# Level 0 of the scores written as a product with an fp32 mask, in a chunked recurrence with a mixture of experts behind it

### Which function is being tuned?

```python
# x: (8, 1024, 128) fp32; H = 2 heads of 64
h = layernorm(x) * (1 + ca) + sa
# r, k, v, w from h and the h of the token before
def step(S, inputs):
    rt, kt, vt, wt = inputs
    kv = kt[..., :, None] * vt[..., None, :]
    y = einsum('bhi,bhij->bhj', rt, S + u[None, :, :, None] * kv)
    S = wt[..., :, None] * S + kv
    return (S, y)
...
x = x + ga * (yn @ W_o)
h = layernorm(x) * (1 + cb) + sb
x = x + gb * ffn(h)      # 8 experts, top 2, capacity 2560
```

### What was edited?

A second mask of ones and zeros in fp32 is made once, by a copy of the byte mask of level 0. At level 0 the scores in PSUM are multiplied with it, and the product is written to the same elements of A as before. Where the mask is zero the product writes a zero, and the copy left what was there; those elements are written by later levels of the same tile, or are zero. The levels 1 to 6 stay as they are.

```diff
@@ build
+        pair_mask = sb("pair_mask", [P, TILE])
@@ make_masks, once
                 dve.wait_ge(S["masks_ready"], 1)
+                v.tensor_copy(pair_mask[:, :], level_mask[:, 0, :]).then_inc(S["masks_ready"], 1)
+                dve.wait_ge(S["masks_ready"], 2)
@@ mid of VectorE, for each tile and level
                 last.then_inc(S["r_scaled"], 1)
                 second = halves(A[:, p, :, :, :].rearrange("p c h t -> p (c h t)"), h)[:, :, 1, :]
-                v.copy_predicated(second, level_mask[:, lv, :], scores[(lv + p) % 2][:, :]).then_inc(S["a_copied"], 1)
+                if lv == 0:
+                    v.tensor_tensor(second, scores[p][:, :], pair_mask[:, :], ALU.mult).then_inc(S["a_copied"], 1)
+                else:
+                    v.copy_predicated(second, level_mask[:, lv, :], scores[(lv + p) % 2][:, :]).then_inc(S["a_copied"], 1)
```

### What does the profiler show before the change?

How to read it: one execution, slowest core, us unless ns; L and a number is a source line. 1 busy time by engine, 2 the same in 40 slices (tenths; PEclk the granted TensorE clock), 3 DMA queues, 4 the chain that set the end, 5 groups by cost and what they waited for, 6 DMA issues and landing times. The chain is left out here.

```text
span 959.7 us, 16200 instructions
## 1 busy us (share of the span) xinstructions
PE 775.7 (81%) x4687; PEld 578.3 (60%) x4687; DVE 629.3 (66%) x2345; ACT 344.8 (36%) x711; POOL 600.3 (63%) x869
## 2 busy tenths in 40 slices
PE   3889988988988898878988621999999999999500
PEld 1456777656755775667668520677777777777400
DVE  1888998898888988988898523343334433443157
ACT  2433444543453445334532220344333433343100
POOL 5234668877787778778776666155555555555544
PEclk9989999999999999999897555899999999999855
DMA  4894000000000000000000001332323223221098
GB/s 135 314 419 169 1 9 21 18 15 18 20 18 14 17 20 18 14 18 20 18 15 18 24 23 59 79 87 61 89 72 79 81 79 88 79 68 53 27 276 249
DMA packets 75509, 69.69 MB, mean 73 GB/s; under 512 B 8878, under 2 KB 67105, under 8 KB 74418
## 3 DMA queue, kind: packets, MB, share of 16 engines
q1 hardware_dynamic: 57778, 47.69, 16.0%
q0 software_dynamic: 9216, 17.07, 5.5%
q10 hardware_dynamic: 8448, 4.20, 1.5%
HBM read 28.48 MB, written 42.53 MB: 74 GB/s over the span
## 5 line engine op out<-in xcount | busy, mean ns | idle before, releaser
L504 POOL DMA_INDIRECT back<-yo,dest x160 | 156.3, 977 | 59.3 <-issue 59.3
L632 ACT ACTIVATE hid<-bank,b_now 128x512 f32<-128x512 f32 x160 | 109.8, 687 | 179.0 <-PE bank L839 178.4
L847 PEld LDWEIGHTS bank<-w2s,hid 128*128 128x128 f32 x1280 | 149.1, 192 | 18.6 <-issue 18.6
L491 POOL DMA_INDIRECT sent<-pay,slot x128 | 133.8, 1045 | 36.1 <-issue 34.3
L735 PE MATMUL scores<-R,K 128*128 128x128 f32 x896 | 134.6, 298 | 22.0 <-issue 14.3
L735 PEld LDWEIGHTS scores<-R,K 128*128 128x128 f32 x896 | 120.0, 205 | 49.0 <-issue 32.4
L847 PE MATMUL bank<-w2s,hid 128*128 128x128 f32 x1280 | 149.2, 275 | 0.0
L839 PE MATMUL bank<-gotT,w1s 128*128 128x512 f32 x320 | 146.2, 600 | 0.1
L1110 DVE TENSOR_TENSOR yo<-bank,b_rep 128x512 f32<-128x512 f32 x40 | 27.7, 692 | 174.8 <-PE bank L847 169.4
L448 POOL TENSOR_TENSOR K<-K,total 128x256 f32<-128x256 f32 x96 | 73.4, 764 | 63.8 <-PE scores L735 63.7
L995 DVE COPY_PREDICATED A<-level_mask,scores 128x512 f32<-128x512 uint8 x112 | 99.0, 884 | 3.5
(11 more groups left out here) (183 smaller groups left out, 1439.6 us busy)
## 6 DMA issues: line engine op xcount, KB each, us to landing
sent<-hid SPq DMA_DIRECT2D x8, 1320.0 KB, 18.7
got<-sent SPq DMA_DIRECT2D x40, 264.0 KB, 2.9
back<-hid SPq DMA_DIRECT2D x8, 1024.0 KB, 19.6
hid<-back SPq DMA_DIRECT2D x32, 256.0 KB, 4.7
x_all<-in_attn_query_dram SPq DMA_DIRECT2D x16, 256.0 KB, 2.8
out_dram<-x_all ACTq DMA_DIRECT2D x16, 256.0 KB, 4.5
back<-yo,dest POOLq DMA_INDIRECT x160
w1s<-in_ffn_w_dram SPq DMA_DIRECT2D x8, 256.0 KB, 2.8
```

The lines of the kernel that those rows point to most:

```text
L491: g.indirect_dma_start(out=sent[:, :], out_offset=bass.IndirectOffsetOnAxis(ap=slot[:, q, k:k + 1], axis=0), in_=pay[:, q, k // TOPK, :], ...
L504: g.indirect_dma_start(out=back[:, :], out_offset=bass.IndirectOffsetOnAxis(ap=dest[:, i % FT, j:j + 1], axis=0), in_=yo[:, q, j, :], in_o ...
L632: a.activation(hid[:, i % 2, f, :], bank[f][:, :], ACT.Gelu_apprx_tanh, bias=b1_now[:, half, f:f + 1]).then_inc(S["gelu_ready"], 1)
L847: last = m.matmul(bank[4 + q][:, j * C:(j + 1) * C], hid[:, q, f, j * P:(j + 1) * P], w2s[:, buf, f, :], start=(f == 0), stop=(f == FB - 1))
```

### How long did it take before?

| | |
|---|---|
| median of 3 runs | 957.35 us (953.16 to 958.35) |
| the profiled execution | 961.45 us, span 959.7 us |
| VectorE busy | 629.3 us (66%) |
| TensorE matmul busy | 775.7 us (81%) |
| GpSimd busy | 600.3 us (63%) |
| masked copies into A (112) | 99.0 us, 884 ns each |
| scaling of R by the totals (192) | 86.7 us, 452 ns each |

### What did the forecast say?

In the attention stage VectorE was taken as tightest, busy 28.3 of 32 us per tile, with TensorE close behind at 28.2. The sum was 957.4 - 0.75 x 9.3 + 0.7 = 951 us, range 945.5 to 957.

### Faster or slower?

Run time stayed within half a per cent, down by 0.45%.

| | before | after |
|---|---|---|
| median, same chips | 956.46 us (14 runs, 951.20 to 959.71) | 951.42 us (14 runs, 948.55 to 957.42) |
| ratio | | 0.9955, 95% interval 0.9936 to 0.9975 |
| profiled execution | 961.45 us, span 959.7 us | 957.42 us, span 955.7 us |
| VectorE busy | 629.3 us | 617.3 us |
| TensorE matmul busy | 775.7 us | 778.2 us |

By the ratio the kernel is 4.3 us faster (2.4 to 6.1 us); the two medians alone say 5.0. Each profiled execution is as slow as the slowest of its kernel's timed runs or slower, so they are read here for durations and waits, and not for the size of the gain.

What follows compares the result with a forecast made beforehand.

Steps and rivals of the forecast that it cites:

- The instruction's own saving: Level 0 on VectorE: a masked copy of 1.30 us becomes a product of 0.70 to 0.75 us, 0.58 us less per tile.
- Durations taken for time on the path: Attention stage, VectorE: 0.58 us less in each of 16 tiles, 9.3 us in all.
- The price of the mask: Copying the mask, done once, gives back about 0.7 us of the saving.
- The share that reaches the end: Attention stage: three quarters of the 9.3 us counts, as the saving turns into a wait where TensorE is later.
- the likeliest class: Whole kernel: faster by over 0.5%, chance 0.66, against 0.28 for within 0.5% and 0.06 for slower by over 0.5%.
- What the forecast said of the place of the loss: Behind the level 0 copy VectorE goes on without a wait in most tiles; the saving is lost where TensorE is later.
- The forecast's own rival: Level 0 product held up by GpSimd to 2.1 us, kernel near 970 us; slower by over 0.5% had chance 0.06.

### Why was the prediction right in its range and too high in its gain?

**The instruction's own saving: right.** The forecast was that the masked copy at level 0 is slow because it writes in pieces of one or two elements, 1.30 us against 0.70 us from level 2 on, and that a product, which reads one operand from PSUM and one from SBUF, takes 0.70 to 0.75 us. It took 0.692 us in all 16 tiles. VectorE had 9.8 us less to do, where 9.3 was forecast. The section on the TRN2 errata in "VectorE: DVE Perf Modes" of the Trainium skill gives (N + 151) / 0.96 ns for an fp32 tensor_tensor, which is 691 ns for 512 elements; the trace agrees with 692.

**Durations taken for time on the path: a little high.** The forecast multiplied the difference of durations by 16. But where VectorE doesn't wait, the next instruction started 1.11 us after the start of the masked copy, before its 1.30 us were over, and 0.60 us after the start of the product. That is 0.51 us per tile, some 8 us in all as an estimate.

**The price of the mask: a little high.** 0.7 us was taken, the copy took 0.43 us once.

**The share that reaches the end: wrong in size.** The forecast took three quarters of the saving, because TensorE is nearly as busy as VectorE; no row stood behind the three quarters. 4.3 of 9.8 us arrived (2.4 to 6.1), less than half. The gain forecast was 6.3 us. That the time of 951 us forecast lies so close to the 951.4 us measured is in part luck: the kernel before ran at 956.5 us in the same comparison and not at 957.4, which hides part of the missing gain. And the likeliest class, faster by over 0.5%, missed narrowly: the ratio is 0.9955, so 0.45% faster.

**What the forecast said of the place of the loss: its step failed.** It said that VectorE goes on behind the copy without a wait in most tiles, "so the saving is on its path". The first half is true: the next instruction waited for TensorE in three of fifteen tiles before and in four after. The second doesn't follow from it, as VectorE can come too early at a later instruction as well. The next instruction, the residual add, needs TensorE's output projection, which stands in TensorE's queue behind the matmuls for V and the transposes of K and needs nothing from the copy. In a tile that starts at 380 us in both traces the wait ahead of the residual add went from 0.88 to 1.51 us, by just the 0.63 us saved. From 125 to 500 us the wait for this projection went from 1.8 to 4.4 us, and the wait for the scores, mostly further on in the tile and ahead of the scaling of R, from 6.7 to 8.2 us.

**The main cause, stated outright.** The kernel is faster because the level 0 write takes 0.69 us and not 1.30 us on VectorE. It is faster by less than half of that because, for the most part, VectorE then waits for TensorE instead, which is nearly as busy: from 125 to 500 us these waits grew by 4.3 us in the two profiled executions. Another 1.8 us or so was never on the path, as the end of the masked copy lay under the next instruction. Two measurements show that the length of the step counts in one direction and no longer in the other. With the product made twice the kernel took 964.5 us, 13 us more than the changed kernel (some 7 us of it from the added work; idle time of 5.7 us without a releaser came with it). With the product cut to 16 of its 512 columns, which saves another 8.3 us of VectorE, it took 953.1 us, no less than the changed kernel's 951.4.

Which of TensorE's works holds VectorE back isn't shown. With three of GpSimd's eight row sends per tile left out, the kernel took 937.3 us with the masked copy and 938.8 us with the product, and the idle time ahead of the residual add rose from 5.8 to 12.7 us, which goes with the output projection. But with the projection moved to the end of the step before, in both kernels, that wait was gone (0.4 and 0.8 us in all), and the kernel with the product still stood at 0.9952 of the kernel before, as without the move (0.9955). The product was worth 9.2 us in that pair (7.2 to 11.0; 959.9 against 950.8 us in the mean) because the kernel with the masked copy got slower by the move. VectorE's wait for the scores rose in its place, from 6.4 to 19.9 us with the masked copy and from 8.2 to 11.4 us with the product (125 to 476 us).

**Rivals.** The clock explains little: a line through each kernel's own runs gives 957.6 us before and 952.2 us after at an equal mean granted clock of 0.915, so the gain is there at equal clock too. That GpSimd's sends are the cause fell too, since without three of them no gain of the product was to be seen (four runs each, 2.1 us faster to 5.6 us slower). The forecast's own rival, a product stretched to 2.1 us by GpSimd, didn't happen: 691 to 693 ns in every tile. The scaling of R at level 0, whose two inputs are both in SBUF, took between 418 and 2120 ns for one half before the change. "GPSIMD Engine Reference" in the Trainium skill, section "Specifications", says that GpSimd shares its SBUF interfaces with VectorE and contends with VectorE's instructions of two SBUF inputs; this trace agrees, and the product has only one. Before the change the two halves took 2.49 us in the tile at 316 us, where GpSimd's products on K and on the totals ran beside them, and 1.18 us in the tile at 380 us, where GpSimd was sending rows. This scaling stays a source of scatter: from 31 to 553 us it took 28.0 us before, 25.3 us after and 29.0 us with the product cut to 16 columns, one execution each, which is as much as the gain.

**What stays open.** How the 4.3 us split over the tiles can't be read from one trace of each, as the single executions differ by as much (948.6 to 957.4 us for the changed kernel). Why VectorE waits so much more for the scores once the output projection stands earlier, and why more so with the masked copy, was not tried. Nor was the product of 16 columns together with the early projection, which would show whether the wait for the scores takes the next saving as well.

### What carries over to other kernels?

When two engines are both near 90% busy in a stage, don't take a share of a saving from the averages. Look at the next instructions of the engine behind the one that gets shorter, tile by tile: where one of them has a release from another engine that doesn't depend on the change, the saving counts only up to it. Add up start to start and not durations, as the end of one instruction can lie under the next. An experiment that shortens the same step once more shows at once whether there is anything left to gain. Taking the waited-for work out of the stretch, in both kernels, needs care: here the wait came up again at another place, and only the comparison of each kernel with its own version without the move showed it.

A masked copy into pieces of one or two elements costs nearly double here (1.30 against 0.70 us for 128x512). A product with ones and zeros into every second element costs 0.69 us; it can stand in for the copy as long as writing zeros in the gaps is harmless.

### What did the runs show of the hardware that was not expected?

- Less work on TensorE made the kernel slower. With 256 matmuls of 128x64 left out the time rose from 956.9 to 963.5 us, while the mean granted clock of a run fell from 0.917 to 0.890. At the rate of the next point such a fall would cost about 15 us, an estimate far outside the clocks that it was taken from. That the clock is the cause is argued from this and was not tested at an equal clock.
- The mean granted clock goes with much of the spread of one kernel's runs. Over 57 runs of the kernel before, the time falls by 0.54 us for each 0.001 of clock; over the 14 runs of the changed kernel by 0.57 us.
- One more VectorE instruction per tile brought a wait of 1.0 to 1.4 us, which the profile puts down to no other engine, into each loop pass from 220 to 420 us, in the midst of work that had nothing to do with it. Added instructions as probes can cost more than their duration.
